# A graph network of three hops: gathers and scatters of 125 rows in place of 128

**Profiler page.** The page is one execution under the profiler, slowest core; times in us unless marked ns, Lnnn a source line. Parts: engine busy times, 40 slices in busy tenths (PEclk is TensorE's granted clock), DMA queues, the critical chain, the costliest instruction groups (busy, mean ns, idle before and its releaser), DMA issues. The chain is left out here.

```text
span 2322.0 us, 23791 instructions
## 1 busy us (share of the span) xinstructions
PE 1109.6 (48%) x5076; PEld 902.2 (39%) x5076; DVE 1376.7 (59%) x6337; ACT 805.1 (35%) x2503; POOL 1442.0 (62%) x1415
## 2 busy tenths in 40 slices
PE   0000254555755545844025598664304659766530
PEld 0000133434644433833024386664203448556420
DVE  8888644444244644287666427548756652965980
ACT  0000144442244554056334216336434322622430
POOL 1000677774435657677767756777777775774776
PEclk9999976555565676555568768655557877865555
DMA  9100333332112332154467536224447653843661
GB/s 372 78 0 0 118 104 104 109 106 64 52 66 81 111 111 92 46 169 165 146 225 231 175 94 183 85 86 169 169 146 259 211 160 105 267 135 99 230 215 35
DMA packets 152747, 312.05 MB, mean 134 GB/s; under 512 B 35456, under 2 KB 40990, under 8 KB 152476
## 3 DMA queue, kind: packets, MB, share of 16 engines
q1 hardware_dynamic: 100604, 202.11, 25.3%
q0 software_dynamic: 44800, 82.81, 11.8%
q10 hardware_dynamic: 7200, 25.60, 2.8%
HBM read 175.45 MB, written 143.35 MB: 137 GB/s over the span
## 5 line engine op out<-in xcount | busy, mean ns | idle before, releaser
L481 POOL DMA_INDIRECT tr<-ntab_d,tidx x400 | 411.5, 1029 | 172.3 <-issue 119.6
L514 POOL DMA_INDIRECT ntab_d<-rt,lidx x400 | 418.3, 1046 | 143.8 <-issue 122.3
L481 POOL DMA_INDIRECT tr<-in_x_dram,tidx x200 | 196.8, 984 | 405.9 <-DVEq L686 235.7
L1207 PE MATMUL ps<-rt,wr 128*128 128x128 f32 x1200 | 261.9, 394 | 241.5 <-DVE wr L843 208.5
L1033 ACT ACTIVATE sqj<-ps,invc 128x128 bf16<-128x128 f32 x600 | 213.1, 373 | 363.2 <-PE ps L1207 361.5
L1207 PEld LDWEIGHTS ps<-rt,wr 128*128 128x128 f32 x1200 | 233.8, 293 | 266.7 <-DVE wr L843 229.4
L1146 PE MATMUL ps<-ident,rt 128*128 128x128 f32 x600 | 130.6, 357 | 355.3 <-DVE rt L895 320.8
L514 POOL DMA_INDIRECT out_dram<-rt,lidx x200 | 211.9, 1059 | 85.5 <-issue 60.6
L843 DVE TENSOR_SCALAR wr<-segbc,lcol,wcol 128x128 f32<-128x128 uint8 x600 | 170.6, 366 | 122.4 <-PE ps L1207 122.4
L1146 PEld LDWEIGHTS ps<-ident,rt 128*128 128x128 f32 x600 | 89.9, 184 | 383.2 <-DVE rt L895 342.4
L481 POOL DMA_INDIRECT xr<-in_x_dram,hidx x200 | 197.6, 988 | 63.6 <-issue 63.6
(11 more groups left out here) (226 smaller groups left out, 2135.2 us busy)
## 6 DMA issues: line engine op xcount, KB each, us to landing
agg_d<-rt SPq DMA_DIRECT2D x100, 256.0 KB
relr<-rel_d SPq DMA_DIRECT2D x100, 256.0 KB, 3.8
xr<-agg_d SPq DMA_DIRECT2D x100, 256.0 KB, 2.9
hr<-in_x_dram SPq DMA_DIRECT2D x49, 512.0 KB, 3.8
out_dram<-hr SPq DMA_DIRECT2D x49, 512.0 KB, 2.7
ntab_d<-thT ACTq DMA_DIRECT2D x50, 500.0 KB, 6.0
rel_d<-relr SPq DMA_DIRECT2D x50, 256.0 KB, 2.1
acc_d<-xr SPq DMA_DIRECT2D x50, 256.0 KB, 2.7
```

Source lines behind the costliest of these rows:

```text
L481: G.indirect_dma_start(out=buf[:, (g % TS) * GT + t, :], out_offset=None, in_=table[:, :], in_offset=bass.IndirectOffsetOnAxis(ap=idx[:, g ...
L514: G.indirect_dma_start(out=(out if h == HOPS - 1 else ntab_d)[:, :], out_offset=bass.IndirectOffsetOnAxis(ap=lidx[:, g * GT + t:g * GT + t ...
L1207: ins = T.matmul(ps[B_T + j % 2][:, t, :], wr[:, (j % 2) * GT + t, :], rt[:, j * GT + t, :], start=True, stop=True)
```

**Starting point.**

- median of 3 runs: 2322.17 us (2321.16 to 2332.6)
- profiled execution: 2324.21 us, its span 2322.0 us
- VectorE, busy: 1376.7 us (59%)
- GpSimd, busy: 1442.0 us (62%)
- TensorE matmul, busy: 1109.6 us (48%)
- ScalarE, busy: 805.1 us (35%)
- granted TensorE clock, mean of the span: 0.678
- bytes moved by DMA: 312.05 MB, 134 GB/s

**Reference program.**

```python
N_HOPS, N_ENTITIES, EMB, N_EDGES, N_REL = 3, 50000, 128, 25000, 64   # the sizes of the data
h = maximum(layernorm(x), 0.0)              # x: 50000 x 128, float32
agg = entity_emb = h
out = zeros_like(entity_emb)
for _ in range(N_HOPS):
    h = agg[head]; t = agg[tail]; rel = edge_emb[edge_type]
    att = sum((h @ q_w) * tanh(rel * t @ k_w), axis=1)
    e = exp(att - segment_max(att, head)[head])
    w = e / segment_sum(e, head)[head]
    summed = segment_sum(w[:, None] * rel * t, head)
    agg = summed / maximum(cnt, 1.0)[:, None]
    agg = agg / maximum(norm(agg), 1e-12)
    out = out + agg + entity_emb
return x + out
```

**Patch.** Each gather and each scatter takes partitions 0 to 124 (`0:R`, R = 125) of its data and of its index column, where it took all 128. As the padding rows of the rings `tr` and `xr` are no longer written by gathers, VectorE sets partitions 96 to 127 of both rings to zero once at the start (each 32 partitions x 2560 elements). Number, order and waits of the indirect DMAs stay.

```diff
             def fetch(buf, g, t, table, idx, done):
-                G.indirect_dma_start(out=buf[:, (g % TS) * GT + t, :], out_offset=None, in_=table[:, :],
-                                     in_offset=bass.IndirectOffsetOnAxis(ap=idx[:, g * GT + t:g * GT + t + 1], axis=0)
+                G.indirect_dma_start(out=buf[0:R, (g % TS) * GT + t, :], out_offset=None, in_=table[:, :],
+                                     in_offset=bass.IndirectOffsetOnAxis(ap=idx[0:R, g * GT + t:g * GT + t + 1], axis=0)
                                      ).then_inc(done, 16)
...
                         G.indirect_dma_start(out=(out if h == HOPS - 1 else ntab_d)[:, :],
-                                             out_offset=bass.IndirectOffsetOnAxis(ap=lidx[:, g * GT + t:g * GT + t + 1], axis=0),
-                                             in_=rt[:, g * GT + t, :], in_offset=None, bounds_check=N - 1,
+                                             out_offset=bass.IndirectOffsetOnAxis(ap=lidx[0:R, g * GT + t:g * GT + t + 1], axis=0),
+                                             in_=rt[0:R, g * GT + t, :], in_offset=None, bounds_check=N - 1,
                                              oob_is_err=False).then_inc(s_sc[g % RS], 16)
...
             ch(V.memset(zeros, 0.0))
+            ch.note(V.memset(tr[96:P, :, :], 0.0))
+            ch.note(V.memset(xr[96:P, :, :], 0.0))
             dve.sem_inc(s_zero, 1)
```

**Estimate beforehand.** It took GpSimd to bound the kernel in part, POOL and issue being 15% of the last chain; 2322 - 6 (shorter DMAs) + 1 (memsets) gave about 2317 us at best, 2318 expected, range 2285 to 3300 us.

**Outcome.** Run time went up by 9.1%.

The changed kernel took 2533.01 us (median of 10 runs, 2526.23 to 2540.79), the kernel before 2322.98 us beside it (10 runs); the ratio is 1.0907, interval 1.0884 to 1.0929: 9% slower, 210 us. The profiled execution has a span of 2533.6 us.

The account below looks back on a forecast made before the run.

Parts of the forecast that it names:

- forecast of no change: Whole kernel: 2318 us expected against 2322 before; chance of no change 0.40.
- If the time of one goes by its rows, three rows fewer save at most 22 ns.: Each gather or scatter: 3/128 of its 0.94 to 0.98 us saved, the 0.30 us of issue stays; path gains at most 6 us.
- The rival: 25 rows to each of five engines.: Each indirect DMA: GpSimd may need 25 steps for 8, 1.0 us more, about 3500 us; slower in all had chance 0.42.
- The milder form: Each indirect DMA takes 0.1 us more, kernel about 2400 us; slower in all had chance 0.42.
- the case without a penalty: Indirect DMAs of 125 rows are not slowed by their row count; kernel 2318 us.
- the slow form: Rows dealt to five engines make each indirect DMA slower; strongest size 1.0 us each, about 3500 us for the kernel.
- the three chances: Whole kernel: 0.18 faster, 0.40 no change, 0.42 slower.
- GpSimd and issue are 15% of the chain, some 350 us: Chain that ended last: at 1.27 us each, it holds some 275 indirect DMAs, so the path gains at most 6 us.
- In the rival all 1400 DMAs count: GpSimd has little idle time beside its issues, so 1.0 us more for each DMA gives about 3500 us.
- The two memsets take 4.6 us: VectorE's start: 3.5 us falls into its wait for the first loads, so the sort starts 1 to 1.5 us later.
- The bytes of the queue fall by about 2%: Indirect DMA queue: nothing waits for these bytes, as it fills 11.8% of the DMA engines' span.

**Why the forecast of no change was wrong.**

**The main cause.** An indirect DMA of 125 rows occupies GpSimd longer than one of 128: 1.21 us in place of 0.94 for a gather, 1.19 in place of 0.98 for a scatter. Over 1400 of them GpSimd is busy 322.9 us longer; 106 us of that come out of its idle time, mostly waits for free buffers and finished rows, and the rest makes the kernel 210 us slower (2533.01 us, ratio 1.0907). Gathers of 125 rows alone cost 128 us, scatters alone 74 us. A small memset ahead of each of the 128-row DMAs, which leaves rows and packets as they were, cost 72 us: 53 to 60% of the GpSimd time that it adds reaches the end, 62 to 65% in the change. TensorE was slower too (matmuls busy 1168.9 us in place of 1109.6, mean granted clock 0.653 in place of 0.678), but it did not hold up GpSimd, whose waits for others, the sort left out, fell from 212 to 102 us.

**Why 125 rows take longer.** What counts is not the number of rows but how many equal shares they make. With counts from 16 to 128 in one kernel a gather took about 0.835 us plus 0.0134 us for each row of one share, if the rows are split into as many equal shares as their number allows, up to 16: 128 = 16 x 8 took 0.944 us, 126 = 14 x 9 0.969, 125 = 5 x 25 1.182, 124 = 4 x 31 1.279, and the primes 113 and 127 2.351 and 2.537 us. With 112 rows in every DMA the kernel was back at 2314.01 us, with 126 at 2346.28. The packets say the same: a gather of 121 = 11 x 11 rows has eleven packets of eight rows and eleven of three. A DMA of 125 rows has 80: 15 of eight rows and 5 of one row (five shares of 25), 16 of 4 bytes as before, and 44 of 32 or 4 bytes, four for each of eleven engines without rows (that last attribution is worked out from the counts, as the trace doesn't name the engine). The Trainium skill, "DMA: Bandwidth & Descriptors", in the section on why a DMA increments its semaphore by 16, has this rule: the number of engines is the largest one up to 16 that divides the slowest dimension on both sides, and for a DMA issued by GpSimd all 16 engines post to the semaphore whatever its shape. The runs agree, with eleven equal shares for 121 rows, and with at least 16 packets of 4 bytes in every DMA. The exception that it names, some direct copies dealt to all 16 engines whatever their number of rows, is not what the indirect DMAs here do.

**Step by step.**

- *"If the time of one goes by its rows, three rows fewer save at most 22 ns."* This failed. 16 rows fewer in the same 16 shares, 128 to 112, save 22 ns (11 ns in the kernel with 112 rows everywhere), so three would be worth 4 ns at most, and going from 16 shares to 5 costs 210 to 270 ns on top.
- *The rival: 25 rows to each of five engines.* The mechanism was named and is right, as far as the packets show it (five equal shares; the trace doesn't name the engines), but it was priced at 1.0 us and about 3500 us for the kernel, from half of the 0.94 us going by steps. It is 0.265 us for a gather and 0.207 for a scatter: only about 0.11 of the 0.94 us goes by the rows of a share (8 x 0.0134), the rest is fixed. The milder form that was also named, 0.1 us more for each and about 2400 us, was nearer; at its rate (78 us for 140 us added) the measured 336 us would have read as about 2510 us. But the point was put on the case without a penalty, 2318 us, so the sum held nothing for the number of shares, because the slow form seemed too slow, though slower had the largest of the three chances (0.42). The range of 2285 to 3300 us holds 2533 by its width alone. No row supported that choice: the profile before held no DMA with another count of rows, and 32 packets, two for each of 16 engines, already suggested that the rows are dealt out by engines.
- *GpSimd and issue are 15% of the chain, some 350 us, so what a DMA gains or loses counts for 275 of the 1400.* Mis-sized. The shares of that chain sum to 37% of the span: the rest was not followed. In the run with a small memset ahead of each 128-row DMA the chain covers 98% of the span, and there

```profile
POOL 37%; DVE 21%; PE 19%; issue 10%; ACT 7%; DMA 4%; POOLq 0%; SPq 0%; DVEq 0%; ACTq 0%
```

  GpSimd is 37%, 7 of them the memsets; the 10% of issue are not split by engine, so the two make at most 47%. Measured by the runs, 53 to 70% of the time added to GpSimd reaches the end, 62 to 65% in the change, as if some 900 of the 1400 counted.
- *In the rival all 1400 DMAs count, as GpSimd has little idle time left.* For 1400 us more this may hold, but not for the measured size: beside its issues and the wait for the sort GpSimd had 212 us of waits, and gave up 110 of them against some 324 us added, a third.
- *The two memsets take 4.6 us, and the sort starts 1 to 1.5 us later.* They take 2 x 2.19 us with a pause of 0.48 us between, and the sort starts 2.0 us later (8.68 for 6.66 us), the first gather 2.5. Right in kind, and no part of the loss that matters.
- *The bytes of the queue fall by about 2%, and nothing waits for them.* They did not fall but rose, from 82.81 to 83.12 MB: the gathers move 1.23 MB less (3 x 800 rows of 512 bytes), and 46200 new packets of 32 bytes bring 1.48 MB. That bytes matter little is borne out: with 112 rows the queue moved 73.05 MB, and the kernel gained only 6 us.

**What stays open.** Gathers also land later, 3.3 us after issue in place of 2.6 in the median, of which 0.27 is GpSimd's own time. VectorE waits longer for them: for `tr` in hops 1 and 2 207.9 us in place of 77.3, and 116.4 with the memsets ahead of 128-row DMAs. That the later landing has a part of its own in the loss is not excluded: in the gathers of hops 1 and 2 the memsets cost 3 us for 34 added and the change 61 for 106, while in hop 0 both cost two thirds of what they added. No run kept GpSimd's time and changed the landing alone, and none brought the memsets to the full dose. Nor was it found why 120 rows take 34 ns more than 128 with the same share of eight, why a gather of 125 rows took 1.182 us in the kernel of many counts and 1.209 in the changed one, or why a scatter lost less (0.207 us) than a gather (0.265).

**What to carry to other kernels.**

Give an indirect DMA a number of rows that splits into 16 equal shares, padding rows included: here 128 rows are faster than 125 by 0.27 us and than 127 by 1.6 us, and leaving rows out pays next to nothing (11 to 22 ns for 16 of them). Before taking a share of the chain of waits as the weight of an engine, add up the shares of its line: one that sums to 37% says nothing of the other 63%. And where a rival's mechanism is plain from the rows but its price is a guess, let the point follow the mechanism at a mild price, rather than drop it because its strongest form seems too slow.

**What the runs showed of the hardware.**

- The time of GpSimd for an indirect gather is nearly all fixed (0.84 us for 16 rows, 0.94 for 128), and grows by some 13 ns for each row of the longest share, so that 127 rows take 2.5 us.
- The rows of an indirect DMA are split into equal shares, as many as the largest divisor up to 16: 121 rows give eleven packets of 8 rows and eleven of 3, 124 rows twelve of 8 and four of 7.
- Fewer shares mean more packets: a DMA of 127 rows has 272, one of 125 has 80, one of 126 has 48, one of 112 or 128 has 32. In every case this is 16 for each packet of a share and 16 more, as if engines without rows got as many packets as the others; the trace doesn't name the engines.
- Sizes of the packets of the indirect queue, counted in the traces before and after (packets of fewer bytes than 4096 in the scatters are those with dropped rows):

```
bytes                     before    after
4                          22400    38472
32                             0    46200
512                            0     6328
1048 to 4096               22400    21000
```

- A GpSimd memset of 0.22 us ahead of a gather lengthens the pace by only 0.085 us: part of it falls into the 0.30 us of issue.
